# One low half of a split weight cut into four pieces and spread over the first iterations of an expert loop

## The chip, the core and the metric

The kernel runs on one core of one Trainium2 chip. The metric is the device time of one execution in microseconds; lower is better. Three executions before the change took 364.22, 364.78 and 366.58 us, a median of 364.78.

## The reference

A tensor of 4 x 32 x 32 x 64 goes through four layers, each a normalisation, an operation and a residual sum:

1. a spherical convolution (a transform over the longitudes, a Legendre transform, a product with weights for each mode, and back),
2. a mixture of 16 experts with the two best of them for each token,
3. a 3 x 3 convolution with a kernel made of the signs and magnitudes of its weights,
4. a mixture of 8 experts chosen for each image.

The change touches layer 2. With t the normalised tokens (4096 of 64 values), it computes

```
logits   = t @ gate_w + gate_b                     # 16 for each token
dispatch = softmax over all, the best two kept and scaled to sum 1
h1, h2   = t @ w1[e], t @ w2[e]                    # 64 -> 128, for each of the 16 experts
hidden   = silu(h1) * h2
out      = sum over e of dispatch[e] * (hidden @ w3[e])
```

All 16 experts are computed for all tokens; the gate is zero where an expert was not chosen.

## The kernel before

**Split weights.** The products of layer 2 run in float16. So that they keep more than float16's accuracy, each weight is scaled by a power of two and split in two float16 tensors, a high half (the rounded weight, made by ScalarE, `high_half`) and a low half (what the rounding lost, made by VectorE, `low_half`, L316 to L321). TensorE multiplies with both and sums them in PSUM. `low_half` computes raw * scale - high over the whole weight: for w2 that is 128 partitions x 2048 columns, 128 for each of the 16 experts. Its raw weight lies in `Wm[3]`. Every low half adds one to the semaphore `w_lo`; the order is gate_w, w1, w2, and later the convolution's kernel and the weights of layer 4.

**The expert loop.** The tokens are in four groups of 1024 (`cp`, 0 to 3). The loop has 64 iterations (`it`), sixteen experts (`e`) for each group. An iteration has two halves of 512 tokens, called units here: unit u = 2 * it + half. The work of a unit goes through four engines:

- TensorE, `hidden` (L631 to L643): the two matmuls of h1 (L638, L639), then the two of h2 (L642, L643). h1 alternates between two banks of PSUM, h2 between three. The h2 of unit u waits until VectorE is done with unit u - 3.
- ScalarE (L955): silu of h1 into one of four buffers `ssb` in `Wm[2]`.
- VectorE (L1341): the gated intermediate, scaled h2 times silu, into one of four buffers `tsb` in `Wm[3]`. It counts in `t_ok`.
- GpSimd (L1079): the intermediate times the gate of its tokens, into one of eight buffers `hid`. Some units go through VectorE instead: the first two of the loop (L1347) and, in each group, the second unit of experts 2, 6 and 10 (L1353).
- TensorE, `down` (L645 to L654): three iterations later, w3 times `hid`, summed over the experts in PSUM.

The gates of a group are computed on VectorE (`gate_logits`, `gate_choice`, `gate_dense`), turned by TensorE, written to DRAM, and read back by SP's queue, one row for each iteration and all partitions (`gbc`, a ring of eight). GpSimd's first product waits for the first of these rows.

**Order.** Each engine runs its instructions in the order in which the code lists them, and waits on semaphores. Nothing plans the order at run time. VectorE's list ahead of the loop (L1316 to L1329) adds the result of layer 1 to the four groups, normalises group 0 (`ln_a`, `ln_b`, `ln_c`), splits it (`split_low`, L1169), makes the low half of w2 (L1325), and computes the gates of group 0. TensorE turns the split tokens (`turn`, L562), ScalarE copies them to SBUF (`xt_out`, L893), and TensorE multiplies them with the gate weights (`gates`, L569) and begins the loop. It waits for `w_lo` at 1 ahead of the gate matmuls and at 3 ahead of the loop.

In the loop VectorE's list has, behind its two units, a piece of other work that depends on the iteration. In the first group: `ln_a` of the next group in iteration 0, `ln_b` (a row sum, L1157) in iteration 1, nothing in iteration 2, `ln_c` (the normalisation, L1164) in iteration 3, the split (L1169) in iteration 4. Between `ln_b` and `ln_c` GpSimd computes the inverse root (L1037, L1038) at the end of its iteration 1. In iteration 11 VectorE makes the last two low halves.

**Memory.** `regU` holds 4096 columns. It had the mode sums of layer 1 (`U`, L154), read for the last time by the transform back (L527), which ends before the loop; after the loop the first half of it takes hidden values of layer 4 (L184).

Of the kernel before, what the change touches and what calls it, by code (L numbers as in the profile page):

```python
# [12 lines left out]
ALU = mybir.AluOpType  # L13
# [9 lines left out]
E0, HID = 16, 128  # L23
# [3 lines left out]
CH = 512  # L27
# [14 lines left out]
S_W1, S_GW, S_W2, S_CV, S_F1, NS = 0, 1, 2, 3, 4, 5  # L42
# [31 lines left out]
def by_dve(u):  # L74

    return u < 2 * FIRST or u % 2 == 1 and u // 2 % E0 in DVE_GATES


def dve_units(u):

    return sum(by_dve(i) for i in range(u))


def build(nc, t, out):
    ctx = ExitStack()
    with ctx:
        def sb(name, shape, dt=F32):
            return ctx.enter_context(nc.sbuf_tensor(name, shape, dt))

        def sem(name):  # L90
            return ctx.enter_context(nc.semaphore(name))
# [3 lines left out]
        Wm = [sb(f"Wm{i}", [P, NM * 2 * C // 2]) for i in range(LP)]  # L95
        regL = sb("regL", [P, LP * NM * 32])
        regG = sb("regG", [P, 2 * NM * P])
        regU = sb("regU", [P, NM * P])
# [31 lines left out]
        sc, inv = sb("sc", [P, NS]), sb("inv", [P, NS])  # L130
# [41 lines left out]
        f1x = regG[:, 6528:7552].bitcast(F16).rearrange("p (b k a n) -> p b k a n", b=B, k=2, a=2)  # L172
        f2x = regG[:, 7552:8064].rearrange("p (b k c) -> p b k c", b=B, k=2)
        ssb = [Wm[2][:, i * CH:(i + 1) * CH] for i in range(4)]
        tsb = [Wm[3][:, i * CH:(i + 1) * CH] for i in range(4)]
        gbc = [Wm[4 + i // 2][:, (i % 2) * 2 * CH:(i % 2 + 1) * 2 * CH] for i in range(RING)]
        hid = [regL[:, i * CH:(i + 1) * CH] for i in (0, 1, 2, 3, 4, 5, 13, 14)]
        XT = [regL[:, 3072 + i * 512:3584 + i * 512].bitcast(F16) for i in range(2)]
# [39 lines left out]
        w_hi, w_lo = sem("w_hi"), sem("w_lo")  # L218
# [32 lines left out]
        wsplit = [  # L251
            (w1r, (w1s[:, 0, :], w1s[:, 1, :])),
            (gwr[:, :], (gws[:, 0, :], gws[:, 1, :])),
            (w2r, (w2s[:, 0, :], w2s[:, 1, :])),
            (cva.rearrange("p (k c) -> p k c", c=C), (cvs[:, :, 0, :], cvs[:, :, 1, :])),
            (f1r, (f1s[:, 0, :], f1s[:, 1, :])),
        ]
# [58 lines left out]
        def low_half(dve, i):  # L316

            raw, out16 = wsplit[i]
            dve.wait_ge(w_hi, i + 1)
            nc.vector.scalar_tensor_tensor(out=out16[1], in0=raw, scalar=sc[:, i:i + 1], in1=out16[0],  # L320
                                           op0=ALU.mult, op1=ALU.subtract).then_inc(w_lo, 1)  # L321

        def routing(dve, step):

# [56 lines left out]
        def gates_here(eng, it):  # L381

            eng.wait_ge(g_in[it % RING], 16 * (it // RING + (it % RING >= FIRST)))
# [70 lines left out]
        def _(pe):  # L454
# [98 lines left out]
            def m1_take(u):  # L553
                if m1_use[u]:
                    pe.wait_ge(m1_free, m1_use[u])
# [38 lines left out]
            def conv(g):  # L594
                t0, n = cgroups[g]
                pe.wait_ge(m0_free, m0_use[f"X{min(t0 + n, NT - 1) // PAIR}"] + 1)
                if g == 0:
                    pe.wait_ge(edge_ok, 8)
                    pe.wait_ge(w_lo, S_CV + 1)
                m1_take(f"C{g}")  # L600
                for i in range(n):
                    for tap in range(TAPS):
                        dh, dw = divmod(tap, 3)
                        last = mm(M1[:, i * P:(i + 1) * P], XC[dw][:, t0 + i + dh, :],  # L604
                                  cvs[:, tap].rearrange("p a c -> p (a c)"), start=(tap == 0), stop=(tap == TAPS - 1))
                last.then_inc(m1_ready, 1)
# [24 lines left out]
            def hidden(it, half):  # L631
                cp, e = divmod(it, E0)
                u = 2 * it + half
                x = XT[cp % 2][:, half * CH:(half + 1) * CH]
                ws = slice(e * HID, (e + 1) * HID)
                if u >= 2:
                    pe.wait_ge(silu_ok, u - 1)
                mm(h1p[u % 2], w1s[:, 0, ws], x, start=True, stop=False)  # L638
                mm(h1p[u % 2], w1s[:, 1, ws], x, start=False, stop=True).then_inc(h1_ready, 1)  # L639
                if u >= 3:  # L640
                    pe.wait_ge(t_ok, u - 2)
                mm(h2p[u % 3], w2s[:, 0, ws], x, start=True, stop=False)  # L642
                mm(h2p[u % 3], w2s[:, 1, ws], x, start=False, stop=True).then_inc(h2_ready, 1)  # L643

# [42 lines left out]
            for it in range(NP_ * E0):  # L687
                cp, e = divmod(it, E0)
# [446 lines left out]
        def _(dve):  # L1135
# [11 lines left out]
            def ln_a(u, src):  # L1147

                i = ln_set[u]
                step(v.reduce_sum(s1[i], src, X))  # L1150
                step(v.tensor_scalar(s1[i], s1[i], -1.0 / C, None, ALU.mult))  # L1151
                v.tensor_tensor(xc[i], src, wide(s1[i]), ALU.add).then_inc(ln_xc, 1)
# [13 lines left out]
            def split_low(u, src):  # L1166
                dve.wait_ge(split_hi, split_use[u] + 1)
                dve.wait_ge(ln_xh, ln_use[u] + 1)
                v.tensor_tensor(xs[:, :, 1, :], src, xs[:, :, 0, :], ALU.subtract).then_inc(split_lo, 1)  # L1169

            def tiles(k):
                return res[:, k * PAIR:(k + 1) * PAIR, :]
# [129 lines left out]
            def hk(k):  # L1302
                return xh3[:, k * PAIR:(k + 1) * PAIR, :]
# [18 lines left out]
            ln_c("P0", xh[:, :, :])  # L1322
            add_spherical(3)
            split_low("P0", xh[:, :, :])
            low_half(dve, S_W2)  # L1325
            dve.wait_ge(conv0_ok, 4)
            gate_logits(0)
            gate_choice(0)
# [1 line left out]
            for it in range(NP_ * E0):  # L1330
                cp, e = divmod(it, E0)
                more = cp + 1 < NP_
                for half in range(2):
                    u = 2 * it + half
                    dve.wait_ge(silu_ok, u + 1)
                    dve.wait_ge(h2_ready, u + 1)
                    if 4 <= u < 2 * FIRST + 4:
                        dve.wait_ge(hid_dve, u - 3)
                    elif u >= 4 and not by_dve(u - 4):
                        dve.wait_ge(hid_ok, u - 3 - dve_units(u - 3))  # L1340
                    v.scalar_tensor_tensor(out=tsb[u % 4], in0=h2p[u % 3], scalar=inv[:, S_W2:S_W2 + 1],  # L1341
                                           in1=ssb[u % 4], op0=ALU.mult, op1=ALU.mult).then_inc(t_ok, 1)
                    if 2 <= u < 2 * FIRST + 2:
                        g = u - 2
                        dve.wait_ge(t_ok, g + 1)
                        dve.wait_ge(spread_ps, g + 1)
                        v.tensor_tensor(hid[g], tsb[g], gb0[g], ALU.mult).then_inc(hid_dve, 1)  # L1347
                    if it >= FIRST and by_dve(u):
                        dve.wait_ge(t_ok, u + 1)
                        gates_here(dve, it)  # L1350
                        if u >= HSL:
                            dve.wait_ge(y_done, (u - HSL) // 2 + 1)
                        v.tensor_tensor(hid[u % HSL], tsb[u % 4], gbc[it % RING][:, half * CH:(half + 1) * CH],  # L1353
                                        ALU.mult).then_inc(hid_dve, 1)
                if cp >= 2 and e == 0:
                    add_conv(2 * cp - 4)
                if more and e == 0:
                    ln_a(f"P{cp + 1}", tiles(cp + 1))
                if more and e == 1:
                    ln_b(f"P{cp + 1}")  # L1360
                if not more and e == 1:
                    ln_a("L0", tiles(0))
                if cp >= 2 and e == 2:
                    add_conv(2 * cp - 3)
                if not more and e == 2:
                    ln_b("L0")
                if more and e == 3:
                    ln_c(f"P{cp + 1}", xh[:, :, :])

                if cp == 0 and e == 11:  # L1370
                    low_half(dve, S_CV)
                    low_half(dve, S_F1)
                if not more and e == 4:
                    ln_c("L0", hk(0))
                if more and e == 4:
                    split_low(f"P{cp + 1}", xh[:, :, :])
                if not more and e == 5:
                    split_low("L0", hk(0))
                if cp and e == 5:
                    add_experts(cp - 1)  # L1380
                    ln_a(f"X{cp - 1}", tiles(cp - 1))
                if cp and e == 6:
                    ln_b(f"X{cp - 1}")
                if cp and e == 8:
                    ln_c(f"X{cp - 1}", xh[:, :, :])
                if more and e == 8:
                    gate_logits(cp + 1)
                if more and e == 9:
                    gate_choice(cp + 1)
                if not more and e == 9:  # L1390
                    row_sum(0)
                if more and e == 10:
                    gate_dense(cp + 1)
                if cp and e == 11:
                    split_low(f"X{cp - 1}", xh[:, :, :])
# [95 lines left out]
```

## Time and profile before

| what | value |
|---|---|
| median of three executions | 364.78 us |
| the profiled execution | 364.07 us |
| its span, first to last instruction | 361.8 us |
| TensorE busy | 290.2 us, 80% |
| VectorE busy | 271.4 us, 75% |
| GpSimd busy | 220.4 us, 61% |
| ScalarE busy | 192.8 us, 53% |

Busy time is the time in which an engine had an instruction at work. An instruction that stands because a port or an operand is not free counts as busy too, so a long duration of a short piece of work is a wait. In rows PE is TensorE, PEld its weight loads, DVE VectorE, ACT ScalarE, POOL GpSimd. The layer-2 loop runs from about 80 to 295 us.

### The profile page before, as it was taken

How to read it: one execution, taken by the hardware profiler on the slowest of the kernel's cores; microseconds unless marked ns; L12 is line 12 of the kernel's file. 1: busy time of each engine (PE TensorE's matmuls, PEld its weight loads, DVE VectorE, ACT ScalarE, POOL GpSimd, SP SyncE). 2: the span in 40 equal slices, each digit the busy share in tenths (PEclk: the TensorE clock that was granted, in tenths of full speed). 3: DMA queues.
4: the chain of work that ended last, by engine and by line, in shares of the span. 5: the costliest groups of instructions: out<-in, count | busy, mean ns of one | idle time of the engine just before them, and what ended most of it. 6: DMA issues, size and time to landing. Idle time of an engine off the chain costs nothing.

```text
span 361.8 us, 7172 instructions
## 1 busy us (share of the span) xinstructions
PE 290.2 (80%) x2688; PEld 148.7 (41%) x2688; DVE 271.4 (75%) x515; ACT 192.8 (53%) x285; POOL 220.4 (61%) x193
## 2 busy tenths in 40 slices
PE   2684577749899798998998998998999987268940
PEld 2584566624233232332442332542323456264540
DVE  5868446679879959899657889549897475966496
ACT  2658935655456345564635654635465626336831
POOL 6861470200898598976969785964979830173063
PEclk9998879878999999999999999999999999757995
DMA  7998530002973385531764430863331000000002
GB/s 224 421 424 307 192 134 2 1 2 64 405 279 133 117 289 182 176 117 61 248 251 148 169 123 2 308 221 118 118 116 60 1 2 0 2 0 1 5 33 87
DMA packets 14842, 50.11 MB, mean 138 GB/s; under 512 B 2644, under 2 KB 3544, under 8 KB 13400
## 3 DMA queue, kind: packets, MB, share of 16 engines
q1 hardware_dynamic: 14808, 49.66, 37.5%
q8 instruction: 21, 0.34, 0.4%
q14 instruction: 13, 0.11, 0.1%
HBM read 48.34 MB, written 1.31 MB: 137 GB/s over the span
## 4 chain that ended last, share of the span: by engine, by line
PE 39%; DVE 18%; ACT 5%; issue 3%; DVEq 0%; ACTq 0%
PE PC L652 11%; PE PA L638 6%; PE PA L639 5%; PE PC L604 3%; PE PA L642 3%; PE PA L643 3%; DVE Wm L1341 2%; DVE stats L1150 2%; PE PC L642 1%; PE PC L643 1%; ACT Wm L955 1%; ACT regU L1015 1%; DVE stats L1157 1%; DVE stats L1151 1%; PE PC L562 1%
## 5 line engine op out<-in xcount | busy, mean ns | idle before, releaser
L1079 POOL TENSOR_TENSOR regL<-Wm 128x512 f32<-128x512 f32 x114 | 149.3, 1339 | 55.4 <-DMA Wm<-gate_rows 24.7
L955 ACT ACTIVATE Wm<-PA,inv 128x512 f32<-128x512 f32 x128 | 86.9, 687 | 84.9 <-PE PA L639 84.6
L1341 DVE SCALAR_TENSOR_TENSOR Wm<-PA,inv,Wm 128x512 f32<-128x512 f32 x86 | 63.0, 744 | 26.0 <-ACT Wm L955 22.8
L652 PE MATMUL PC<-regL,w 128*64 128x512 f32 x256 | 68.6, 616 | 2.8 <-ACT regL L909 2.8
L638 PE MATMUL PA<-regL,w1s 128*128 128x512 f16 x128 | 49.6, 388 | 0.4 <-ACT Wm L955 0.4
L639 PE MATMUL PA<-regL,w1s 128*128 128x512 f16 x128 | 49.0, 383 | 0.0
L1341 DVE SCALAR_TENSOR_TENSOR Wm<-PC,inv,Wm 128x512 f32<-128x512 f32 x42 | 31.3, 744 | 11.4 <-ACT Wm L955 10.5
L642 PE MATMUL PA<-regL,w2s 128*128 128x512 f16 x86 | 33.2, 386 | 3.4 <-DVE Wm L1341 3.4
L638 PEld LDWEIGHTS PA<-regL,w1s 128*128 128x128 f16 x128 | 12.7, 99 | 55.2 <-ACT Wm L955 44.3
L643 PE MATMUL PA<-regL,w2s 128*128 128x512 f16 x86 | 33.1, 385 | 0.0
L652 PEld LDWEIGHTS PC<-regL,w 128*64 128x64 f32 x256 | 12.9, 134 | 30.0 <-issue 22.1
L480 PE MATMUL PA<-eye_sb 128*128 128x128 f32 x88 | 14.8, 331 | 7.2 <-DMA tab<-in_table 7.2
L562 PE MATMUL PC<-eye,xs 128*128 128x128 f16 x96 | 8.6, 242 | 11.7 <-POOL xs L1091 6.6
L480 PEld LDWEIGHTS PA<-eye_sb 128*128 128x128 f32 x88 | 13.6, 241 | 7.5 <-DMA tab<-in_table 7.2
L642 PE MATMUL PC<-regL,w2s 128*128 128x512 f16 x42 | 15.9, 379 | 0.8 <-DVE Wm L1341 0.8
L643 PE MATMUL PC<-regL,w2s 128*128 128x512 f16 x42 | 15.9, 379 | 0.0
L1038 POOL TENSOR_TENSOR stats<-stats,mhalf 128x8 f32<-128x8 f32 x9 | 14.8, 1644 | 0.8
L642 PEld LDWEIGHTS PA<-regL,w2s 128*128 128x128 f16 x86 | 8.5, 99 | 16.2 <-DVE Wm L1341 6.6
L1037 POOL TENSOR_SCALAR stats<-stats 128x8 f32<-128x8 f32 x9 | 2.5, 280 | 20.2 <-DVE stats L1157 19.9
L639 PEld LDWEIGHTS PA<-regL,w1s 128*128 128x128 f16 x128 | 12.6, 99 | 5.3 <-issue 0.3
L1353 DVE TENSOR_TENSOR regL<-Wm 128x512 f32<-128x512 f32 x12 | 13.9, 1160 | 0.8 <-DMA Wm<-gate_rows 0.4
L1091 POOL TENSOR_TENSOR xs<-regF,xs 128x512 f16<-128x512 f32 x2 | 2.3, 1151 | 18.3 <-ACT xs L794 18.3
(223 smaller groups left out, 538.8 us busy)
## 6 DMA issues: line engine op xcount, KB each, us to landing
Wm<-gate_rows SPq DMA_DIRECT2D x63, 512.0 KB, 4.5
Wm<-in_modes SPq DMA_DIRECT2D x8, 1024.0 KB, 14.6
Wm<-in_w SPq DMA_DIRECT2D x2, 1024.0 KB, 5.9
res<-in_x SPq DMA_DIRECT2D x4, 256.0 KB, 3.8
w2s<-in_pct_inv SPq DMA_DIRECT2D x1, 1024.0 KB, 14.5
out<-res SPq DMA_DIRECT2D x4, 256.0 KB, 2.5
w1s<-in_pct_fwd SPq DMA_DIRECT2D x1, 512.0 KB, 4.7
w<-in_w SPq DMA_DIRECT2D x1, 512.0 KB
```

The costliest lines, as they stand in the source:

```text
L480: mm(PA[:, 3 * CH:3 * CH + P], eye[:, :], eye[:, :], start=True, stop=True)
L562: last = nc.tensor.transpose(M0[:, j * P:(j + 1) * P], xs[:, j].rearrange("p a c -> p (a c)"), eye16[:, :])
L638: mm(h1p[u % 2], w1s[:, 0, ws], x, start=True, stop=False)
L639: mm(h1p[u % 2], w1s[:, 1, ws], x, start=False, stop=True).then_inc(h1_ready, 1)
L642: mm(h2p[u % 3], w2s[:, 0, ws], x, start=True, stop=False)
L643: mm(h2p[u % 3], w2s[:, 1, ws], x, start=False, stop=True).then_inc(h2_ready, 1)
L652: last = mm(yp[C * half:C * half + C, :], w3[:, e, :], hid[(2 * it + half) % HSL], start=(e == 0), stop=(e == E0 - 1))
L955: acti(ssb[u % 4], h1p[u % 2], ACT.Silu, scale=inv[:, S_W1:S_W1 + 1]).then_inc(silu_ok, 1)
L1038: nc.gpsimd.tensor_tensor(rstd[i], var[i], mhalf[:, :], ALU.pow).then_inc(ln_rs, 1)
L1079: nc.gpsimd.tensor_tensor(hid[u % HSL], tsb[u % 4], gbc[it % RING][:, half * CH:(half + 1) * CH], ALU.mult).then_inc(hid_ok, 1)
L1341: v.scalar_tensor_tensor(out=tsb[u % 4], in0=h2p[u % 3], scalar=inv[:, S_W2:S_W2 + 1], in1=ssb[u % 4], op0=ALU.mult, op1=ALU.mult).then_in ...
L1353: v.tensor_tensor(hid[u % HSL], tsb[u % 4], gbc[it % RING][:, half * CH:(half + 1) * CH], ALU.mult).then_inc(hid_dve, 1)
```

## The change

The low half of w2 is made in four pieces of 512 columns, so of four experts each. The first stands where the whole stood, ahead of the loop. The other three stand at the end of VectorE's iterations 1, 2 and 3. As the raw w2 is thus still read in the loop, the buffers `tsb` can't lie on it any more: they move from `Wm[3]` to the first half of `regU`. TensorE waits for the pieces where it first needs them, ahead of the h2 of units 8, 16 and 24 (experts 4, 8 and 12 of group 0); and as w2 now adds four to `w_lo`, the convolution waits for 7 in place of 4.

```diff
-        tsb = [Wm[3][:, i * CH:(i + 1) * CH] for i in range(4)]
+        tsb = [regU[:, i * CH:(i + 1) * CH] for i in range(4)]
...
+        def low_part(dve, i, part, parts=4):
+
+            raw, out16 = wsplit[i]
+            n = E0 * HID // parts
+            cs = slice(part * n, (part + 1) * n)
+            dve.wait_ge(w_hi, i + 1)
+            nc.vector.scalar_tensor_tensor(out=out16[1][:, cs], in0=raw[:, cs], scalar=sc[:, i:i + 1],
+                                           in1=out16[0][:, cs], op0=ALU.mult, op1=ALU.subtract).then_inc(w_lo, 1)
...
                 if g == 0:
                     pe.wait_ge(edge_ok, 8)
-                    pe.wait_ge(w_lo, S_CV + 1)
+                    pe.wait_ge(w_lo, S_CV + 4)
...
                 if u >= 3:
                     pe.wait_ge(t_ok, u - 2)
+                if u in (8, 16, 24):
+                    pe.wait_ge(w_lo, 3 + u // 8)
                 mm(h2p[u % 3], w2s[:, 0, ws], x, start=True, stop=False)
...
             split_low("P0", xh[:, :, :])
-            low_half(dve, S_W2)
+            low_part(dve, S_W2, 0)
             dve.wait_ge(conv0_ok, 4)
...
                 if more and e == 3:
                     ln_c(f"P{cp + 1}", xh[:, :, :])
 
+                if cp == 0 and e in (1, 2, 3):
+                    low_part(dve, S_W2, e)
```

## Rows read from the trace of the kernel before

**Rows 1.** Timeline of VectorE: start us, duration us, instruction [idle before it <- releaser].

```profile
77.52 2.34 DVE L320 SCALAR_TENSOR_TENSOR w2s<-Wm,sc,w2s 128x2048 f16<-128x2048 f32 x1
...
80.44 0.35 DVE L1245 SCALAR_TENSOR_TENSOR lg<-PC,inv,gb 128x128 f32<-128x128 f32 x1 [0.58 <-PE PC L569]
```

**Rows 2.** Timeline of ScalarE, the copy of the turned tokens.

```profile
78.78 1.02 ACT L893 ACTIVATE regL<-PC 128x1024 f16<-128x1024 f16 x1 [0.40 <-PE PC L562]
```

**Rows 3.** Timeline of TensorE, the gate matmuls.

```profile
79.95 0.38 PE L569 MATMUL PC<-gws,regL 128*128 128x32 f16 x8 [1.26 <-DVE w2s L320]
```

**Rows 4.** Timeline of TensorE, the three waits of iterations 3 to 5.

```profile
91.79 0.39 PE L642 MATMUL PA<-regL,w2s 128*128 128x512 f16 x1 [0.52 <-DVE Wm L1341]
...
95.18 0.39 PE L642 MATMUL PA<-regL,w2s 128*128 128x512 f16 x1 [0.37 <-DVE Wm L1341]
...
98.81 0.39 PE L642 MATMUL PC<-regL,w2s 128*128 128x512 f16 x1 [0.62 <-DVE Wm L1341]
```

**Rows 5.** Timeline of VectorE, units 4 to 8.

```profile
90.99 0.74 DVE L1341 SCALAR_TENSOR_TENSOR Wm<-PA,inv,Wm 128x512 f32<-128x512 f32 x1
91.65 0.74 DVE L1341 SCALAR_TENSOR_TENSOR Wm<-PC,inv,Wm 128x512 f32<-128x512 f32 x1
92.81 1.65 DVE L1353 TENSOR_TENSOR regL<-Wm 128x512 f32<-128x512 f32 x1 [0.42 <-DMA Wm<-gate_rows]
94.38 1.40 DVE L1341 SCALAR_TENSOR_TENSOR Wm<-PA,inv,Wm 128x512 f32<-128x512 f32 x2
96.33 1.76 DVE L1164 TENSOR_TENSOR xh<-Wm,stats 128x512 f32<-128x512 f32 x1 [0.55 <-POOL stats L1038]
98.02 0.74 DVE L1341 SCALAR_TENSOR_TENSOR Wm<-PC,inv,Wm 128x512 f32<-128x512 f32 x1
```

**Rows 6.** Busy time by stretch: PE, PEld, DVE, ACT, POOL, granted clock, DMA.

```profile
99.00:115.00 16.00, 16.00 (x82) 5.33 (x80) 13.61 (x41) 10.22 (x16) 15.89 (x13) 1.00 0.67 245
120.00:125.00 5.00, 3.15 (x15) 0.82 (x12) 5.00 (x5) 2.23 (x4) 3.12 (x3) 1.00 0.29 94
```

**Rows 7.** Timeline of VectorE, unit 17.

```profile
108.92 0.75 DVE L1341 SCALAR_TENSOR_TENSOR Wm<-PC,inv,Wm 128x512 f32<-128x512 f32 x1 [0.31 <-ACT Wm L955]
```

**Rows 8.** Timeline of VectorE in layer 1.

```profile
10.72 0.69 DVE L1152 TENSOR_TENSOR regG<-res,gd 128x512 f32<-128x512 f32 x1
...
14.69 0.68 DVE L1164 TENSOR_TENSOR regG<-regG,gd 128x512 f32<-128x512 f32 x1
...
39.44 0.75 DVE L1214 SCALAR_TENSOR_TENSOR regU<-PC,tab,xc 128x512 f32<-128x512 f32 x1 [2.92 <-ACT xc L856]
```

**Rows 9.** Timeline of GpSimd, the one product at 96.28.

```profile
96.28 1.26 POOL L1079 TENSOR_TENSOR regL<-Wm 128x512 f32<-128x512 f32 x1
```

**Rows 10.** Timeline of GpSimd from the loop's first gate row.

```profile
91.41 2.50 POOL L1079 TENSOR_TENSOR regL<-Wm 128x512 f32<-128x512 f32 x2 [24.74 <-DMA Wm<-gate_rows]
94.00 0.52 POOL L1037 TENSOR_SCALAR stats<-stats 128x8 f32<-128x8 f32 x1
94.60 1.69 POOL L1038 TENSOR_TENSOR stats<-stats,mhalf 128x8 f32<-128x8 f32 x1
96.28 18.61 POOL L1079 TENSOR_TENSOR regL<-Wm 128x512 f32<-128x512 f32 x14
```

**Rows 11.** Timeline of VectorE, the two low halves of iteration 11.

```profile
120.38 1.45 DVE L320 SCALAR_TENSOR_TENSOR cvs<-regT,sc,cvs 128x576 f16<-128x576 f32 x1
121.75 2.28 DVE L320 SCALAR_TENSOR_TENSOR Wm<-Wm,sc 128x1024 f16<-128x1024 f32 x1
```

**Rows 12.** Timeline of GpSimd, its product beside them.

```profile
119.94 1.27 POOL L1079 TENSOR_TENSOR regL<-Wm 128x512 f32<-128x512 f32 x1 [2.96 <-issue]
```

**Rows 13.** Timeline of GpSimd in layer 1, two inverse roots.

```profile
10.26 1.67 POOL L1038 TENSOR_TENSOR gd<-gd,mhalf 128x8 f32<-128x8 f32 x1
...
14.90 1.96 POOL L1038 TENSOR_TENSOR gd<-gd,mhalf 128x8 f32<-128x8 f32 x1
```

**Rows 14.** Timeline of TensorE, its longest wait of the first group.

```profile
124.75 0.39 PE L642 MATMUL PA<-regL,w2s 128*128 128x512 f16 x1 [1.85 <-DVE Wm L1341]
```

## The prediction

> **What bounds the kernel now.** I read the page first: TensorE is busy 290.2 of 361.8 us, VectorE 271.4, but an average says nothing of the two places that this change touches, the 8 us ahead of the expert loop and its first iterations. So I read the timelines there, engine by engine, and for every start asked what had ended just before it.
>
> Ahead of the loop the low half of w2 runs on VectorE from 77.52 to 79.86, and VectorE then stands idle for 0.58 us until 80.44, because the gate logits have not come from TensorE [rows 1]. The path to those logits passes VectorE by: ScalarE copies the transposed tiles from 78.78, released by TensorE's transposes, and ends at 79.80 [rows 2]; TensorE's gate matmuls start at 79.95 [rows 3]. That row names the low half as releaser. I don't follow it: in the code the gate matmuls wait for the copy (m0_free) and for w_lo at 1, which was met by an earlier low half. The low half is therefore wholly covered, by transposes, copy and gate matmuls, with 0.58 us to spare.
>
> In iterations 3 to 5 it is the other way round. TensorE's second product (L642) waits three times for VectorE's gated intermediate, 0.52, 0.37 and 0.62 us, the last time for unit 8 (a unit is one expert's half of 512 columns) [rows 4]. VectorE meanwhile runs almost without a hole from 90.99 to the start of unit 8 at 98.02: its only waits are 0.42 us for a gate row and 0.55 us for GpSimd's root [rows 5]. From 99 to 115 TensorE is busy 16.00 of 16.00 us [rows 6], so what it loses at 98.81 is not won back there; VectorE is then the follower (at 108.92 it waits for ScalarE's silu, which follows TensorE's product) [rows 7], and everything later hangs on that.
>
> **The change, part by part.** *Three quarters leave the time before the loop.* This gives nothing: VectorE only waits longer for the gate logits, which come at 80.44 as before. The same cover hides the first quarter. TensorE's wait for w_lo at 3 was met at 79.86, ahead of its first product; now it is met at about 78.1. Gain 0, at most the 0.06 us between the end of the copy and the end of the low half.
>
> *The intermediates move to the mode sums' memory.* No wait hangs on it: the mode sums were last read before the loop, and the last stage writes there after it. An instruction of the same shape that wrote to that memory took 0.75 us [rows 8] against 0.74 into the old place [rows 5]. Cost 0.
>
> *TensorE's waits at units 8, 16 and 24.* Quarter 1 ends at about 91.6; unit 8's second product runs between those of 91.79 and 95.18. The other two quarters are ten microseconds early. Behind each wait stands all of TensorE's queue, but the waits are met: cost 0. No DMA is added and nothing passes SP's or GpSimd's queue.
>
> *Three quarters enter VectorE's queue* at the end of iterations 1, 2 and 3, ahead of units 4, 6 and 8. What one costs: a quarter of 2.34 us is 0.59 [rows 1], and the 512-column units follow each other at 0.66 [rows 5]; I take 0.6 where GpSimd doesn't interfere. Where it does the price is another. The normalisation at 96.33 came just behind a GpSimd product that ran from 96.28 for 1.26 us [rows 9], and took 1.76 [rows 5]: it ended 0.55 after that product. The product of unit 5 at 92.81 took 1.65 and also ended 0.55 after GpSimd's second product, which ended at 93.91 [rows 5, 10]. A low half of 576 columns, issued at 120.38 into GpSimd's product of 119.94 to 121.21, took 1.45, and the one right behind it, 1024 columns worth 1.17 by the rate of rows 1, took 2.28 [rows 11, 12]. So a VectorE instruction with both inputs in SBUF waits until GpSimd's product is through, then works its 0.6; and when two follow each other GpSimd gets a product in between, while its queue is full. It is full from 96.28: fourteen products in 18.61 us without a hole [rows 10].
>
> The Trainium skill has this as a rule (SBUF — State Buffer, "Who interferes with whom"): a VectorE instruction with two SBUF inputs and a GpSimd one that reads SBUF exclude each other, and the first holds the port pair for its whole length. For the products the trace agrees, with the 0.55 above.
>
> Now the path, with the old times in brackets:
> - Quarter 1 starts at 90.99, GpSimd is idle until 91.41, so it costs 0.6. Units 4 and 5 are 0.6 later. GpSimd's first product, held up until about 91.6, is 0.2 later, so its second ends at 94.1. Unit 5's product was waiting anyway, 0.42 for its gate row and then for GpSimd; it ends 0.55 behind, at 94.65 (94.46). Of 0.6, 0.2 is left.
> - Quarter 2 then goes from 94.6 to about 95.3, GpSimd's short instruction slipping in before it. Units 6 and 7 end at 96.7 (95.78). GpSimd's root, 1.69 us from 94.60 [rows 10], is kept from starting: in the first stage a root issued at 14.90 into a VectorE instruction of 14.69 took 1.96 instead of 1.67 [rows 8, 13]. I take 0.2 for the later issue and 0.35 for that: it ends at 96.85 (96.29). The 0.55 that VectorE waited for it swallows most of the quarter; the normalisation starts at 96.9 (96.33), 0.55 later.
> - The next GpSimd product is again just ahead, so the normalisation ends at 98.65 (98.09). Quarter 3 is right behind it, and GpSimd, whose queue is full, gets one product of 1.25 in between: 1.25 + 0.6, less the 0.1 by which instructions overlap, is 1.75. Unit 8 starts 0.55 + 1.75 = 2.3 later.
>
> TensorE's product that waited for unit 8 until 98.81 starts at 101.1, and all after it 2.3 us later. The profiled execution took 364.07 (a span of 361.8 and what lies around it), so 366.4; the median of the runs, 364.78, is 0.7 above that execution, and so I predict a median of **367.1**, 0.6% slower. From below, quarter 3 gets ahead of GpSimd (0.6) and the root isn't held up (0.25 left at the normalisation): 0.85. From above, the root is held for all of quarter 2: 2.5. TensorE's longest new gap is about 2 us; the old gap of 1.85 at 124.75 [rows 14] lies in a stretch with a granted clock of 1.00 [rows 6], so I charge nothing for the clock.
>
> **The rivals.** *Nearly hidden.* The two waits swallow quarters 1 and 2, and quarter 3 takes the port first: 0.85, so 365.6. For it speaks that the order between two waiting engines has one clear case here, rows 11. Chance 0.20.
>
> *The root blocks VectorE.* Quarter 2 meets GpSimd's root, which could hold it until 96.4. It then ends at 97.0, units 6 and 7 at 98.4, and the normalisation starts 2.0 later; with quarter 3's 1.75 that is about 3.8, 368.6, slower by over 1%. It decides from the point where the root is running as quarter 2 is issued. Against it: at 10.72 VectorE's two-input instruction took its plain 0.69 inside a root of 10.26 to 11.93 [rows 8, 13]. By the rule of the skill's section named above the root, reading SBUF, would hold the pair for its whole length; that row disagrees. Chance 0.10.
>
> *Faster.* If the row that names the low half as releaser of the gate matmuls is right, they start up to 2.34 - 0.59 = 1.75 earlier, and the choice, the gate rows and the loop with them; with the quarters nearly hidden that is 0.85 - 1.75 = -0.9, 363.9, and with my 2.3 it is 365.3. Against it stands the copy's end at 79.80, which the low half does not touch [rows 2]. Chance 0.05 for the first.
>
> That the change doesn't do what it says I leave aside: the quarters are where the code puts them.
>
> **How the numbers follow.** My forecast has 0.60; nearly hidden 0.20, the root 0.10, faster 0.05, and 0.05 for mixtures of the delays that end above 1%. The forecast's own range is 366.3 to 367.9 (1.5 to 3.1, for the port's order). For 8 in 10 the range must take most of the nearly hidden case and the lower edge of the root's: 365.2 to 368.5. One per cent, about what a measurement tells from no change, is 3.65 us: slower by more takes 368.4, half of the root's case and the mixtures, 0.10; faster by more takes 361.1, which no case reaches, 0.02; the rest, 0.88, is within.
>
> **What would show it.** Gate matmuls still at 79.95 and logits at 80.44, with VectorE idle about 2.2 us ahead of them. Quarter 1 near 0.6 us, quarter 2 0.6 to 0.7, quarter 3 near 1.85 with a GpSimd product inside. The root 0.3 longer. TensorE's wait for unit 8 grown from 0.62 to about 2, the product behind it near 101.1, then no holes until 117. I am wrong if the gate matmuls start earlier, if quarter 3 is as short as 0.6, or if TensorE wins the time back by the end of the first sixteen iterations.

## The result, and the profile after

Twelve executions of each kernel: a median of 365.03 us before and 368.21 us after, 3.18 more. The ratio is 1.0075, with a 95% interval of 1.0058 to 1.0092, so the kernel is slower by 2.1 to 3.4 us. The profiled execution took 367.45 us, its span is 365.1 (361.8 before).

VectorE's timeline of the changed kernel, ahead of the loop (start us, duration us, instruction, [idle before it <- releaser]):

```profile
77.34 0.75 DVE L329 SCALAR_TENSOR_TENSOR w2s<-Wm,sc,w2s 128x512 f16<-128x512 f32 x1
80.26 0.35 DVE L1256 SCALAR_TENSOR_TENSOR lg<-PC,inv,gb 128x128 f32<-128x128 f32 x1 [2.17 <-PE PC L578]
```

and TensorE's, the gate matmuls:

```profile
79.78 0.38 PE L578 MATMUL PC<-gws,regL 128*128 128x32 f16 x8 [1.27 <-ACT regL L904]
```

The piece ahead of the loop takes 0.75 us, and VectorE waits 2.17 us for the logits where it waited 0.58 [rows 1]. The gate matmuls have the same idle time before them, 1.27 for 1.26 [rows 3], and the row now names the copy as releaser: the low half never held them.

VectorE of the changed kernel from the end of iteration 1 to unit 8:

```profile
90.82 0.74 DVE L329 SCALAR_TENSOR_TENSOR w2s<-Wm,sc,w2s 128x512 f16<-128x512 f32 x1
...
92.91 1.55 DVE L1364 TENSOR_TENSOR regL<-regU,Wm 128x512 f32<-128x512 f32 x1
94.39 0.74 DVE L329 SCALAR_TENSOR_TENSOR w2s<-Wm,sc,w2s 128x512 f16<-128x512 f32 x1
95.05 1.40 DVE L1352 SCALAR_TENSOR_TENSOR regU<-PA,inv,Wm 128x512 f32<-128x512 f32 x2
96.71 1.77 DVE L1175 TENSOR_TENSOR xh<-Wm,stats 128x512 f32<-128x512 f32 x1 [0.27 <-POOL stats L1049]
98.40 1.75 DVE L329 SCALAR_TENSOR_TENSOR w2s<-Wm,sc,w2s 128x512 f16<-128x512 f32 x1
100.08 0.74 DVE L1352 SCALAR_TENSOR_TENSOR regU<-PC,inv,Wm 128x512 f32<-128x512 f32 x1
```

The three quarters are the rows of L329: the first two take 0.74, the third, right behind the normalisation, 1.75. GpSimd beside them:

```profile
91.19 2.72 POOL L1090 TENSOR_TENSOR regL<-regU,Wm 128x512 f32<-128x512 f32 x2 [24.06 <-DMA Wm<-gate_rows]
...
94.61 2.07 POOL L1049 TENSOR_TENSOR stats<-stats,mhalf 128x8 f32<-128x8 f32 x1
...
97.89 1.71 POOL L1090 TENSOR_TENSOR regL<-regU,Wm 128x512 f32<-128x512 f32 x1
```

The product of 97.89 is the one that gets in between the normalisation and the third quarter: it ends at 99.60, and the quarter 0.55 later, at 100.15. GpSimd's first two products take 2.72 for 2.50, its root 2.07 for 1.69 [rows 10]: each met a quarter. The first product starts when the first gate row lands, and that lies anywhere from 91.19 to 92.53 in the traces of this case, so I count from it. Unit 8 started 6.61 us after it before (98.02 - 91.41) [rows 5, 10] and starts 8.89 us after it now (100.08 - 91.19): 2.28 later.

TensorE's waits in the first group:

```profile
92.28 0.39 PE L653 MATMUL PA<-regL,w2s 128*128 128x512 f16 x1 [1.18 <-DVE regU L1352]
...
95.84 0.39 PE L653 MATMUL PA<-regL,w2s 128*128 128x512 f16 x1 [0.55 <-DVE regU L1352]
...
100.87 0.39 PE L653 MATMUL PC<-regL,w2s 128*128 128x512 f16 x1 [2.01 <-DVE regU L1352]
...
126.55 0.39 PE L653 MATMUL PA<-regL,w2s 128*128 128x512 f16 x1 [1.85 <-DVE regU L1352]
```

The three waits of [rows 4] have grown from 1.51 to 3.74 us together. The product that waits for unit 8 starts 2.06 later (100.87 for 98.81), the one behind the last wait 1.80 later (126.55 for 124.75 [rows 14]). Then comes something new. By stretch, in the changed kernel (the clock, as a share of 2.4 GHz, is the third number from the end):

```profile
100.00:120.00 20.00, 19.13 (x94) 6.35 (x94) 17.98 (x50) 11.15 (x17) 17.08 (x13) 1.00 0.48 171
120.00:127.00 7.00, 5.15 (x23) 1.52 (x21) 6.93 (x10) 2.92 (x5) 3.38 (x3) 1.00 0.25 71
127.00:131.00 4.00, 4.00 (x11) 1.06 (x11) 1.79 (x4) 0.69 (x1) 4.00 (x4) 0.57 0.99 391
131.00:140.00 9.00, 9.00 (x39) 2.79 (x37) 5.74 (x8) 4.36 (x7) 7.90 (x7) 1.00 0.68 237
```

Behind the wait of 2.01, which ends at 100.87, the clock stays at 1.00; behind that of 1.85, from 127 to 131, TensorE runs mostly at 1.2 GHz. What that costs shows in its sums over the experts:

```profile
127.08 1.68 PE L663 MATMUL PC<-regL,w 128*64 128x512 f32 x4
...
131.57 1.08 PE L663 MATMUL PC<-regL,w 128*64 128x512 f32 x4
...
134.41 1.08 PE L663 MATMUL PC<-regL,w 128*64 128x512 f32 x4
```

From the start of the first to that of the second it is 4.49 us, from there to the third 2.84: 1.65 lost. In the kernel before, the wait of 1.85 is followed by no fall:

```profile
120.00:130.00 10.00, 8.15 (x35) 2.32 (x33) 8.17 (x9) 3.82 (x7) 8.12 (x7) 1.00 0.65 234
```

The stretch of [rows 6] could not have shown that. It ends at 125.00, 0.25 behind the wait, and in the changed kernel too the stretch up to 127.00, 0.45 behind the wait, still reads 1.00.

So the span's 3.3 us are 1.80 of the queue (the three quarters in VectorE's list) and 1.65 of the clock, less 0.15 that comes back later. The second part the prediction did not have. My theory for the tests: the queue's part is that of the three quarters at their places, and the clock's part follows TensorE's long waits, one of which the quarters made. The rivals: the memory, the cutting or TensorE's new waits cost something; each quarter costs alike; the rest of the loss has another cause.

### The profile page after: what moved, and what is told of

Same layout as the page of the kernel before. It is cut to its first block, busy times and chain, and to the rows that moved or that the text cites. A ratio compares the mean times of both kernels' runs of the same rounds, so it can differ in the third digit from the quotient of the medians.

```text
span 365.1 us, 7178 instructions
## 1 busy us (share of the span) xinstructions
PE 289.7 (79%) x2688; PEld 146.6 (40%) x2688; DVE 271.6 (74%) x518; ACT 193.0 (53%) x285; POOL 221.8 (61%) x193
## 4 chain that ended last, share of the span: by engine, by line
PE 41%; DVE 16%; ACT 4%; issue 3%; DVEq 0%; ACTq 0%
PE PC L663 12%; PE PA L647 6%; PE PA L648 5%; PE PA L653 3%; PE PC L613 3%; PE PA L654 3%; DVE regU L1352 2%; DVE stats L1161 2%; PE PC L653 2%; PE PC L654 1%; ACT regU L1026 1%; DVE stats L1168 1%; ACT Wm L966 1%; DVE stats L1162 1%; PE PC L571 1%
## 5 line engine op out<-in xcount | busy, mean ns | idle before, releaser
L1090 POOL TENSOR_TENSOR regL<-regU,Wm 128x512 f32<-128x512 f32 x114 | 150.3, 1347 | 56.8 <-DMA Wm<-gate_rows 24.1
L1352 DVE SCALAR_TENSOR_TENSOR regU<-PA,inv,Wm 128x512 f32<-128x512 f32 x86 | 63.0, 744 | 27.4 <-ACT Wm L966 23.0
L1352 DVE SCALAR_TENSOR_TENSOR regU<-PC,inv,Wm 128x512 f32<-128x512 f32 x42 | 31.3, 744 | 12.1 <-ACT Wm L966 11.3
L1364 DVE TENSOR_TENSOR regL<-regU,Wm 128x512 f32<-128x512 f32 x12 | 14.3, 1194 | 0.4
```

Of the source, the lines that this page charges most:

```text
L1090: nc.gpsimd.tensor_tensor(hid[u % HSL], tsb[u % 4], gbc[it % RING][:, half * CH:(half + 1) * CH], ALU.mult).then_inc(hid_ok, 1)
```

## The experiments

**All four quarters ahead of the loop.** The rest of the change stays.

```diff
-            low_part(dve, S_W2, 0)
+            for part in range(4):
+                low_part(dve, S_W2, part)
...
-                if cp == 0 and e in (1, 2, 3):
-                    low_part(dve, S_W2, e)
```

> The changed kernel with all four quarters of the low half ahead of the loop, one behind the other, the intermediates still in the mode sums' memory and TensorE's three waits kept. Queue theory (the three quarters in the loop cost the time, nothing else): four quarters at 0.66 from start to start are 2.65 us, less than the 2.92 that VectorE has until the gate logits, so the loop begins as in the kernel before, unit 8 starts at 98.0 +- 0.3, TensorE's three waits are again 0.5, 0.4 and 0.6, and the time is that of the kernel before, 365.0 +- 0.5. Rival (the memory, the waits or the cutting cost something): unit 8 at 98.0 and yet 366 or more, or later units slower than 0.744 us.

Measured: 365.03 us, ratio 1.0005 (0.9981 to 1.0029). VectorE:

```profile
78.26 2.73 DVE L329 SCALAR_TENSOR_TENSOR w2s<-Wm,sc,w2s 128x512 f16<-128x512 f32 x4
...
99.13 0.74 DVE L1353 SCALAR_TENSOR_TENSOR regU<-PC,inv,Wm 128x512 f32<-128x512 f32 x1
```

GpSimd's first product:

```profile
92.53 2.50 POOL L1090 TENSOR_TENSOR regL<-regU,Wm 128x512 f32<-128x512 f32 x2 [25.25 <-DMA Wm<-gate_rows]
```

Unit 8 starts 6.60 after that product, as before the change; the absolute 98.0 is missed because the first gate row landed 1.1 later in this execution. TensorE's waits in iterations 3 to 5 came out as 0.15, 1.03 and 0.61, not the 0.5, 0.4 and 0.6 expected. A unit takes 0.74 in the new memory too. So memory, cutting and the three waits for the pieces cost nothing that shows, neither ahead of unit 8 nor in the time.

This execution was one of the slower of the ten, 366.24, and its clock fell as well, behind the wait of 1.85 (it ends at 125.86), although nothing was delayed ahead of it:

```profile
125.00:135.00 10.00, 9.14 (x32) 2.57 (x33) 5.78 (x9) 2.75 (x4) 8.29 (x7) 0.83 0.93 329
```

Its sums over the experts start 4.48 apart there and 2.84 after, so 1.64 are lost. A fall does not need the quarters in the loop.

**The last quarter alone, and the first two alone, in the loop.** In the one, quarters 0 to 2 stand ahead of the loop and only `e == 3` is left. In the other, quarters 0 and 3 stand ahead and `e in (1, 2)` is left, with TensorE's waits counted to match.

```diff
-            low_part(dve, S_W2, 0)
+            for part in range(3):          # the other: (0, 3)
+                low_part(dve, S_W2, part)
...
-                if cp == 0 and e in (1, 2, 3):
+                if cp == 0 and e == 3:     # the other: e in (1, 2)
```

> The changed kernel with the first three quarters ahead of the loop and only the last in it, at the end of iteration 3. Queue theory with the shared port (the last quarter stands directly behind the normalisation, so a GpSimd product gets in between): this one alone delays unit 8 by 1.6 to 1.8 us, to 99.6 to 99.9, and it lasts 1.75; time 366.6 to 367.2, with the 1.7 us of a fallen clock on top if the clock falls again after iteration 10. Rival (each quarter costs a like share): a third of 2.05, unit 8 at 98.7, time 365.8 to 366.1.

> The changed kernel with the first and the last quarter ahead of the loop, the second and third in it, at the end of iterations 1 and 2. Queue theory: VectorE's waits for a gate row and for GpSimd's root swallow most of both, so the normalisation starts 0.4 to 0.55 later and unit 8 at 98.3 to 98.6; time 365.3 to 365.7. Rival (like shares): two thirds of 2.05, unit 8 at 99.4, time 366.6 to 367.2. If the clock falls after iteration 10 although the delay is small, the fall hangs on something other than the size of the delay.

Measured: with the last quarter 368.38 us, ratio 1.0093 (1.0064 to 1.0122); with the first two 365.45 us, ratio 1.0014 (0.9994 to 1.0034). VectorE with the last quarter alone:

```profile
98.87 1.75 DVE L329 SCALAR_TENSOR_TENSOR w2s<-Wm,sc,w2s 128x512 f16<-128x512 f32 x1
100.54 0.74 DVE L1353 SCALAR_TENSOR_TENSOR regU<-PC,inv,Wm 128x512 f32<-128x512 f32 x1
```

GpSimd in that kernel:

```profile
92.25 2.51 POOL L1090 TENSOR_TENSOR regL<-regU,Wm 128x512 f32<-128x512 f32 x2 [25.14 <-DMA Wm<-gate_rows]
```

VectorE with the first two alone, unit 8:

```profile
99.15 0.74 DVE L1353 SCALAR_TENSOR_TENSOR regU<-PC,inv,Wm 128x512 f32<-128x512 f32 x1
```

GpSimd in that kernel:

```profile
92.16 2.50 POOL L1090 TENSOR_TENSOR regL<-regU,Wm 128x512 f32<-128x512 f32 x2 [24.85 <-DMA Wm<-gate_rows]
...
95.36 2.07 POOL L1049 TENSOR_TENSOR stats<-stats,mhalf 128x8 f32<-128x8 f32 x1
```

From the first product, unit 8 starts at 8.29 with the last quarter alone and at 6.99 with the first two: 1.68 and 0.38 more than 6.61. Equal shares fall. Together they make 2.06 of the 2.28; the other 0.22 are the 2.72 of GpSimd's first products, which here are the plain 2.50, as the first gate row landed about 0.8 later, when the first quarter was over or nearly so. (That later row also made me miss the absolute starts by about 0.6.) Two later executions with all three quarters in place bear this out: there the first products are the plain 2.50 and 2.51 too, and unit 8 starts 8.67 and 8.68 after them, 2.06 and 2.07 later than before (the low half moved, the waits filled; both below). The time with the last quarter alone is over a microsecond above what the queue makes of it. Its granted clock by stretch:

```profile
101.00:111.00 10.00, 9.67 (x40) 3.22 (x41) 7.75 (x10) 3.66 (x5) 8.29 (x7) 0.83 0.79 272
111.00:120.00 9.00, 9.00 (x47) 2.99 (x45) 7.42 (x33) 5.81 (x9) 6.95 (x7) 1.00 0.29 93
...
125.00:135.00 10.00, 8.15 (x28) 2.20 (x27) 7.07 (x8) 2.75 (x4) 8.13 (x8) 0.83 0.78 266
```

and TensorE's wait just ahead of the first fall:

```profile
101.33 0.39 PE L653 MATMUL PC<-regL,w2s 128*128 128x512 f16 x1 [2.29 <-DVE regU L1353]
```

So the clock falls behind the wait for unit 8 as well, and in this execution, 369.57 us long, a second time behind the wait of 1.85. By the spacing of the sums the two cost 1.63 and 1.64 us.

**The two large low halves apart.** Layer 4's low half moves from iteration 11 to 13, in the changed kernel and, separately, in the kernel before.

```diff
                 if cp == 0 and e == 11:
                     low_half(dve, S_CV)
+                if cp == 0 and e == 13:
                     low_half(dve, S_F1)
```

> The changed kernel as it is, except that the low half of layer 4's weight moves from iteration 11 to iteration 13, so that the two large low halves no longer stand behind each other on VectorE. Clock theory (the changed kernel loses 1.7 us beyond the queue's 2.0, because TensorE's wait of 1.85 us in iteration 11 is followed by a stretch at 1.2 GHz): without that wait no stretch between 95 and 320 us is below 2.4 GHz, and the time falls by the clock's 1.65 and by most of the 1.85, to 364.7 to 366.0. Rival (the clock falls for the longer waits of iterations 3 to 5): the clock still falls between 120 and 140, and the time falls by at most 1.85, to 366.4 or more.

> The kernel before the change with the low half of layer 4's weight in iteration 13 in place of 11. If TensorE's wait of 1.85 us there comes from the two large low halves standing behind each other, it is gone, and with it the falls of the clock after it: the time falls by 1.9 to 2.5, to 362.3 to 363.0, and against the changed kernel with the same move (364.88) the difference is the change's own 2.0 to 2.3. Rival (the wait only moves to iteration 13): 364.9, with a wait of 1 us or more in iteration 14 or 15.

Measured: the changed kernel 364.88 us, ratio to the kernel before 0.9989 (0.9966 to 1.0013), so that the move makes up for the change; the kernel before 363.40 us, ratio 0.9953 (0.9930 to 0.9976), a gain of 1.7 by the ratio and 2.2 by the medians, where 1.9 to 2.5 was expected. Between the two moved kernels lie 1.3 us by the ratios and 1.5 by the medians, under the 2.0 to 2.3 expected; the intervals are too wide to say whether that differs from the queue's part. The wait of 1.85 is gone in both. That all falls of the clock would go with it was wrong: in the profiled execution of the changed kernel with the move nothing falls after 120, but the clock fell behind the wait for unit 8, 2.01 long there too:

```profile
101.00:111.00 10.00, 9.10 (x38) 2.78 (x38) 7.96 (x11) 3.99 (x6) 8.28 (x7) 0.83 0.64 256
111.00:120.00 9.00, 9.00 (x47) 2.94 (x46) 7.20 (x34) 5.81 (x9) 7.14 (x6) 1.00 0.33 117
```

Either wait can bring a fall and neither must: none followed the 2.01 in the changed kernel's profile, nor the 1.85 in that of the kernel before. The traces of this case have ten such waits in the loop that are not filled, of 1.85 to 2.29 us, and five of them were followed by a fall, which cost 1.63 to 1.65 us each time.

**The long waits filled.** TensorE gets eight spare matmuls, whose result is not read, in each long wait of the changed kernel, and in the one long wait of the kernel before.

```diff
                 mm(h1p[u % 2], w1s[:, 1, ws], x, start=False, stop=True).then_inc(h1_ready, 1)
+                if u in (11, 27):          # kernel before: (27,)
+                    if u == 27:
+                        pe.wait_ge(m1_free, m1_use["T1"] + 1)
+                    for _ in range(8):
+                        mm(M1, w1s[:, 0, ws], x, start=True, stop=True)
```

> The changed kernel with eight spare matmuls of 512 columns on TensorE, whose result nobody reads, in each of its two long waits: ahead of the h2 of unit 11 (the wait for unit 8) and of unit 27 (the wait behind the two large low halves). They are 1.7 us of work in waits of 2.0 and 1.85, so nothing is delayed. Clock theory (1.1 us of the 3.2 are stretches at 1.2 GHz that follow these two waits): between 95 and 320 us no stretch is below 2.4 GHz, unit 8 is as late as before, and the median is 366.0 to 366.8, that is the kernel before's fastest runs plus the queue's 2.0 to 2.3. Rival (the rest of the 3.2 is lost elsewhere, and the clock falls for other reasons): 367.8 or more.

> The kernel before the change with eight spare matmuls, whose result nobody reads, in its one long wait, ahead of the h2 of unit 27. Clock theory: its runs of 366 and more, which are those with a low mean clock, get rarer, and the median falls by 0.3 to 0.7, to 364.2 to 364.6. Rival: as the kernel before, 364.9.

Measured, both beside the same executions of the kernel before (365.64 us): the changed kernel 366.52 us, ratio 1.0029 (1.0006 to 1.0051); the kernel before 364.54 us, ratio 0.9972 (0.9949 to 0.9995). TensorE of the changed kernel with its waits filled:

```profile
101.17 0.39 PE L658 MATMUL PC<-regL,w2s 128*128 128x512 f16 x1 [0.29 <-DVE regU L1357]
```

and its clock by stretch:

```profile
95.00:120.00 25.00, 23.95 (x116) 7.95 (x114) 22.69 (x53) 13.55 (x21) 22.37 (x16) 1.00 0.62 230
120.00:140.00 20.00, 19.88 (x86) 6.21 (x83) 16.07 (x24) 8.56 (x14) 15.34 (x12) 1.00 0.64 213
```

The product that waits for unit 8 is as late as without filling: it starts 9.47 after GpSimd's first product (91.70), against 9.46 with the low half moved. The clock stays at 1.00. Between the two filled kernels lie 1.98 us by the medians, 2.1 by the ratios: the queue's part. Between the unfilled ones it is 3.18 and 2.7. The other 0.6 to 1.2 I put down to the clock; as a difference of separate series it has no interval of its own. What the intervals do show is that filling helps each kernel: the changed one lies at 1.0006 to 1.0051 with its waits filled and at 1.0058 to 1.0092 without, the kernel before, filled, at 0.9949 to 0.9995 of its unfilled time. The clock is at work in the kernel before, too: of the 31 executions beside these runs 16 took 365.64 to 367.46, and of the ten with the wait filled none took more than 364.96.

**The last quarter in iteration 6.**

```diff
-                if cp == 0 and e in (1, 2, 3):
-                    low_part(dve, S_W2, e)
+                if cp == 0 and e in (1, 2, 6):
+                    low_part(dve, S_W2, min(e, 3))
```

> The changed kernel with its last quarter at the end of iteration 6 in place of 3. Queue theory (what costs is the place ahead of unit 8, where TensorE waits for VectorE; from iteration 6 on VectorE waits for others): counted from GpSimd's first product unit 8 starts after 7.0 us, as with two quarters alone, TensorE has no wait in iterations 6 to 9, and the time is that of the run with two quarters, 365.2 to 365.8. Rival (the quarter's 1.7 us come up as a wait of TensorE wherever it is put): TensorE waits 1 us or more in iterations 7 to 9, 366.5 or more.

Measured: 365.71 us, ratio 1.0002 (0.9978 to 1.0026). VectorE:

```profile
98.72 0.74 DVE L1352 SCALAR_TENSOR_TENSOR regU<-PC,inv,Wm 128x512 f32<-128x512 f32 x1
...
105.77 1.76 DVE L329 SCALAR_TENSOR_TENSOR w2s<-Wm,sc,w2s 128x512 f16<-128x512 f32 x1
```

and the only waits of TensorE from 99 to 126:

```profile
99.52 0.39 PE L653 MATMUL PC<-regL,w2s 128*128 128x512 f16 x1 [0.33 <-DVE regU L1352]
...
125.06 0.39 PE L653 MATMUL PA<-regL,w2s 128*128 128x512 f16 x1 [1.85 <-DVE regU L1352]
```

Unit 8 starts 6.99 after GpSimd's first product (91.73), as with two quarters alone. The last quarter is as long as in iteration 3, 1.76 us, and nobody waits for it. The place decides, not the duration.

**The covered time used for something else.** The time ahead of the gate logits takes two quarters and the first part of group 1's normalisation; ScalarE makes its squares there too, row sum and root follow in iteration 0, the normalisation in iteration 1, the last quarters in iterations 5 and 7. The second kernel has layer 4's low half in iteration 13 as well. Of the edit, VectorE's part:

```diff
...
-            low_part(dve, S_W2, 0)
+            low_part(dve, S_W2, 0)
+            low_part(dve, S_W2, 1)
             dve.wait_ge(conv0_ok, 4)
+            ln_a("P1", tiles(1))
             gate_logits(0)
...
-                if more and e == 0:
+                if more and cp and e == 0:
                     ln_a(f"P{cp + 1}", tiles(cp + 1))
-                if more and e == 1:
+                if more and e == (1 if cp else 0):
                     ln_b(f"P{cp + 1}")
...
-                if more and e == 3:
+                if more and e == (3 if cp else 1):
                     ln_c(f"P{cp + 1}", xh[:, :, :])
...
-                if cp == 0 and e in (1, 2, 3):
-                    low_part(dve, S_W2, e)
+                if cp == 0 and e in (5, 7):
+                    low_part(dve, S_W2, (e - 1) // 2)
```

> The covered time used for what the loop's first iterations wait for. Two quarters of the low half and the first part of group 1's normalisation (ln_a, 1.6 us) stand ahead of the gate logits, 2.9 us in all; its squares, row sum and inverse root follow in iteration 0, so the root is done before GpSimd's first product, and the normalisation itself in iteration 1, ahead of that product; the last two quarters stand in iterations 5 and 7, where VectorE waits for others. Queue theory: counted from GpSimd's first product unit 8 starts after 4 to 5 us (6.6 in the kernel before), TensorE's three waits of 0.5, 0.4 and 0.6 shrink to 0.3 us in all, and the time is 1.0 to 1.5 below the kernel before. Rival (TensorE's sums then wait for GpSimd's first products, which cannot start before the first gate row): gain under 0.4.

> The same, with the low half of layer 4's weight in iteration 13 as well, so that TensorE's wait of 1.85 us in iteration 13 goes too. Queue theory: both gains add, 2.8 to 3.8 below the kernel before, and no stretch below 2.4 GHz between 95 and 320 us. Rival (they don't add, as VectorE is late anyway once TensorE runs earlier): no better than the move of layer 4's low half alone, 1.9 to 2.2 below.

Measured, beside 364.51 us of the kernel before: 364.86 us, ratio 1.0001 (0.9980 to 1.0022), and 362.01 us, ratio 0.9920 (0.9892 to 0.9948). In the first, TensorE's waits in iterations 3 to 5 have become one, of 1.26 us where 0.3 in all was expected:

```profile
95.33 0.39 PE L653 MATMUL PA<-regL,w2s 128*128 128x512 f16 x1 [1.26 <-DVE regU L1355]
```

and VectorE stands ahead of it:

```profile
92.99 1.62 DVE L1367 TENSOR_TENSOR regL<-regU,Wm 128x512 f32<-128x512 f32 x1 [1.57 <-DMA Wm<-gate_rows]
...
95.88 0.75 DVE L1355 SCALAR_TENSOR_TENSOR regU<-PC,inv,Wm 128x512 f32<-128x512 f32 x1
```

Unit 8 starts 4.32 after GpSimd's first product (91.56) as hoped, but VectorE's own product of unit 5 now waits 1.57 us for the second gate row, and units 6 and 7 behind it. I had expected a gain of 1.0 to 1.5; the rival, under 0.4, is nearer in its number and in the gate row as the limit, though it is VectorE's product that waits for the row. With layer 4's low half moved as well the kernel beats the kernel before, by 2.5 us by the medians and 2.9 by the ratio, around the lower edge of the 2.8 to 3.8 expected, and so the changed kernel too. That it also beats the move alone (0.9953) is not shown, as the intervals overlap.

## Why the prediction held where it did, and the step that failed

- *Nothing to gain before the loop:* held. The gate matmuls are released by the copy, and VectorE's wait grew by the 1.6 us that it was relieved of.
- *Memory, cutting and TensorE's three waits at 0:* held, by the run with all quarters ahead.
- *Quarters 1 and 2, 0.55 at the normalisation:* counted from GpSimd's first product it starts 0.60 later (96.71 - 91.19 against 96.33 - 91.41). The root was held up by 0.38, as put (0.35); the rival in which the root blocks VectorE did not come about, as quarter 2 took its 0.74 beside it. Quarter 2 was issued first, at 94.39; the rule that I named from the Trainium skill (SBUF — State Buffer, "Who interferes with whom") gives the port pair to the first for its whole length, and the trace agrees in direction: the root, issued at 94.61, shows 0.38 of the 0.52 that the quarter had left. A quarter issued into a running root was not met, so that case is not tested.
- *Quarter 3, 1.75:* measured 1.68 from start to start in company and 1.67 alone. A GpSimd product does get in between (97.89 to 99.60), and the rival with nearly hidden quarters falls.
- *Unit 8 2.3 later:* 2.28 in the profiled execution, 2.06 where the first gate row came after the first quarter: the 0.2 that the sum gives to the first product depends on when that row lands. *All after it as late:* held to iteration 11; of TensorE's 2.06, 0.26 is back by unit 27.
- *The clock at nothing:* this step failed. I took the row of one wait of 1.85 us as a sign that such waits are free. That row ends too early to show a fall [rows 6], and though none followed in that execution, one wait was too few: five of ten were followed by 1.2 GHz, at 1.63 to 1.65 us each. The change made a second such wait, and I put that at 0.6 to 1.2 us. The forecast of 367.1 lacks it. The median of 368.21 lies above the forecast's own range (366.3 to 367.9) and within the wide one (365.2 to 368.5) only by the room left for the root's rival, which did not come about, so by luck. The forecast's own range also reaches further than its sum: its upper end stands for 3.1 us, and the sum's upper bound is 2.5.

One thing stays open: of the twelve executions of the changed kernel none was below 367.09, 2.9 above the fastest of the kernel before's twelve and more than the queue's part, as if at least one of the two waits were always followed by a fall. Whether that is so, and what decides which wait is followed by one, no run here shows.

## What to carry to other kernels

Before work is moved out of a place, look whether that place was covered, and by what: here a row's named releaser said no, and the code and the copy's end said yes. Price a moved VectorE instruction by its neighbours in the new place (a GpSimd product in between made 0.6 into 1.7) and by who waits there (the same 1.76 us cost 1.7 in iteration 3 and nothing in iteration 6). And count TensorE's new waits with the clock that may follow them, not only with their length.

## What the runs showed of the hardware that I had not expected

TensorE's granted clock fell to 1.2 GHz after waits of 1.85 to 2.29 us inside stretches that were otherwise fully busy, but not after each: of two waits of 1.85, in the kernel before and the changed one, only the second was followed by a fall, with the same instructions around both. Of ten such waits traced five were followed by one, at a cost of 1.63 to 1.65 us each. Of the shorter waits in the same loops, up to 1.37 us and from 92 us on, none was. Eight spare matmuls in the wait, 1.7 us of work, kept it at 1.00 in both filled kernels' profiles and took 0.3% off the kernel before.
